# Attention in front of a sparse feed-forward: groups of 512 tokens overlapped on TensorE, loads and casts rearranged

**Trace summary.** How to read it: one execution, slowest core, us unless ns; L and a number is a source line. 1 busy time by engine, 2 the same in 40 slices (tenths; PEclk the granted TensorE clock), 3 DMA queues, 4 the chain that set the end, 5 groups by cost and what they waited for, 6 DMA issues and landing times.

```text
span 1170.6 us, 12716 instructions; the slowest of 8 cores (1159.9 to 1170.6 us)
## 1 busy us (share of the span) xinstructions
PE 1024.9 (88%) x4875; PEld 456.5 (39%) x4875; DVE 201.3 (17%) x581; ACT 278.9 (24%) x419; POOL 182.9 (16%) x229
## 2 busy tenths in 40 slices
PE   2766302999999999999999999999999999999994
PEld 0322101444444444444444444444444444444441
DVE  1365673001100110000100010002001200110542
ACT  0243201430133013301330133012310231023732
POOL 0012403020032003110320032003200311021001
PEclk9666555999999999999999999999999999999997
DMA  9696995999999999999999999999999999999981
GB/s 271 179 300 135 202 197 99 170 169 187 169 169 158 183 168 169 158 186 170 170 161 185 170 164 158 184 171 157 161 184 171 150 161 183 170 172 161 328 315 72
DMA packets 39099, 210.42 MB, mean 180 GB/s; under 512 B 4416, under 2 KB 4800, under 8 KB 22144
## 3 DMA queue, kind: packets, MB, share of 16 engines
q0 software_dynamic: 28544, 165.70, 83.9%
q1 hardware_dynamic: 9552, 42.73, 10.9%
q10 hardware_dynamic: 944, 1.17, 0.4%
HBM read 306.08 MB, written 37.75 MB: 294 GB/s over the span
## 4 chain that ended last, share of the span: by engine, by line
PE 85%; DVE 6%; DMA 3%; issue 3%; ACT 1%; POOL 0%; ACTq 0%; DVEq 0%; POOLq 0%
PE bank L586 39%; PE bank L607 38%; DMA b1f<-b 2%; PE bank L612 2%; DVE sq_scr L765 2%; PE bank L563 1%; PE bank L439 1%; ACT exT L984 1%; PE bank L456 1%; PE bank L447 1%; DMA exg<-x1bf,idx 1%; DVE ring L742 1%; DVE ring L738 1%; PE bank L518 0%; PE bank L520 0%
## 5 line engine op out<-in xcount | busy, mean ns | idle before, releaser
L586 PE MATMUL bank<-exT,ring 128*128 128x512 bf16 x2048 | 456.1, 386 | 13.0 <-ACT exT L984 12.5
L607 PE MATMUL bank<-ring,big 128*128 128x512 bf16 x2048 | 456.4, 379 | 0.0
L586 PEld LDWEIGHTS bank<-exT,ring 128*128 128x128 bf16 x2048 | 202.1, 99 | 261.3 <-issue 29.9
L607 PEld LDWEIGHTS bank<-ring,big 128*128 128x128 bf16 x2048 | 195.0, 98 | 236.1 <-issue 12.7
L995 ACT ACTIVATE big<-bank,b1f 128x512 bf16<-128x512 f32 x256 | 175.8, 687 | 287.4 <-PE bank L586 287.4
L347 POOL DMA_DIRECT2D ring<-w x128 | 73.9, 589 | 469.4 <-PE bank L586 204.3
L984 ACT ACTIVATE exT<-bank 128x1024 bf16<-128x1024 bf16 x32 | 32.5, 1023 | 457.8 <-PE bank L563 457.8
L852 DVE TENSOR_SCALAR outsb<-bank,G 128x512 f32<-128x512 f32 x56 | 42.0, 751 | 485.4 <-PE bank L612 485.4
L355 POOL DMA_INDIRECT exg<-x1bf,idx x32 | 33.2, 1036 | 149.6 <-DVE idx L835 142.0
L834 DVE COPY dg<-bank 128x20 f32<-128x20 f32 x8 | 1.4, 179 | 299.4 <-DMA x1acc<-outsb,idx 266.5
L371 POOL DMA_INDIRECT x1acc<-outsb,idx x28 | 44.5, 1588 | 8.5 <-issue 6.4
(11 more groups left out here) (162 smaller groups left out, 341.8 us busy)
## 6 DMA issues: line engine op xcount, KB each, us to landing
ring<-w POOLq DMA_DIRECT2D x128, 1024.0 KB, 32.3
big<-xT SPq DMA_DIRECT2D x4, 2048.0 KB, 13.5
ring<-x1acc SPq DMA_DIRECT2D x16, 512.0 KB, 14.5
out<-ring SPq DMA_DIRECT2D x16, 512.0 KB, 10.2
ring<-x SPq DMA_DIRECT2D x3, 2048.0 KB, 19.2
x1acc<-ring SPq DMA_DIRECT2D x3, 2048.0 KB, 11.9
x1bf<-ring POOLq DMA_DIRECT2D x3, 1024.0 KB, 14.2
outsb<-x SPq DMA_DIRECT2D x1, 2048.0 KB, 29.3
```

The costliest lines, as they stand in the source:

```text
L586: mm = tensor.matmul(bank[kk % 2][:], slot[gi % RING][:, kt, 128 * jj:128 * (jj + 1)], exT2[e % 2][:, kt * KSEL:(kt + 1) * KSEL], start=(k ...
L607: mm = tensor.matmul(PS4[sN][:], h1T(8 * q + f)[:, 128 * sN:128 * (sN + 1)], slot[gi % RING][:, f, :], start=(q == 0 and f == 0), stop=False)
```

**Timings so far.**

| what | before |
| --- | --- |
| median of 3 runs | 1169.81 us (1168.06 to 1171.84) |
| profiled execution | 1172.16 us, span of the slowest core 1170.6 us |
| TensorE busy | 1024.9 us, 88% of the span |
| VectorE busy | 201.3 us, 17% |
| ScalarE busy | 278.9 us, 24% |
| GpSimd busy | 182.9 us, 16% |
| attention, until the last probabilities are written | 139.2 us after the start |
| first product of the first expert | 202.3 us after the start |
| mean granted clock of TensorE, by core | 0.920 to 0.931 |

**Computes.**

```python
Q  = elu(x @ Wq.T) + 1;  Kf = elu(x @ Wk.T) + 1;  V = x @ Wv.T
num = einsum('bsk,bskm->bsm', Q, cumsum(Kf[..., :, None] * V[..., None, :], axis=1))
den = einsum('bsk,bsk->bs', Q, cumsum(Kf, axis=1))[..., None]
x  = layernorm(x + (num / (den + 1e-6)) @ Wo.T)
Sm = swapaxes(softmax(x @ Wg.T), 1, 2)          # 8 experts x 2048 tokens
G, I = top_k(Sm, 512)
h1 = gelu(x[I] @ W1 + b1)                       # 1024 -> 4096, per expert
y  = zeros_like(x).at[I].add(G * (h1 @ W2 + b2))
x  = layernorm(x + y)
```

**Change tried.** Five things are changed together.

1. Loads: the gate weights, the first x block in two halves, the output weights and the constants go through one queue in a new order. The step table and the bias b1 get semaphores of their own; two constants are set in place of being loaded.
2. Casts: the cast of each x block to bf16 is split into a half on VectorE and a half on GpSimd (for the first block both on VectorE).
3. Gate: in place of 8 products of 512 columns, whose four partial sums are added by a product with `sel32`, there are 32 products of 128 columns, one column group for each token block, and one transpose.
4. TensorE's order: the transposes and masks of group g + 1 come before the projection of group g, and the keys, queries and gate of group g + 2 between its four blocks. The masks of all four blocks have places of their own.
5. VectorE's and ScalarE's orders follow this; the statistics and softmax of a group come one group later.

```diff
+            def t_am(g):
+                tensor.wait_ge(s_feat, 2 * g + 2)
+                tensor.wait_ge(s_vb, g + 1)
+                tensor.wait_ge(s_part, g + 1)
+                if g > 0:
+                    tensor.wait_ge(s_kvs, g)
                 for c in range(4):
                     mm = tensor.transpose(kvt_ps[:, 128 * c:128 * (c + 1)],
                                           KVb[:, 128 * c:128 * (c + 1)], identb)
                 mm.then_inc(s_kvt, 1)
-                if g > 0:
-                    tensor.wait_ge(s_x1p, 4 * g - 1)
                 for j in range(4):
-                    n = 128 * (4 - j)
-                    if j >= 2:
-                        tensor.wait_ge(s_amb, 4 * g + j - 1)
-                    tensor.matmul(bank[3 + j % 2][:, 0:n], KVb[0:QD, 128 * j:128 * (j + 1)],
-                                  Qb[g % 2][:, 128 * j:512],
-                                  start=True, stop=True).then_inc(s_am, 1)
-                if g + 1 < NG:
-                    t_kvq(g + 1)
-                    t_gate(g + 1)
+                    mm = tensor.matmul(am_ps[j], KVb[0:QD, 128 * j:128 * (j + 1)],
+                                       Qb[g % 2][:, 128 * j:512],
+                                       start=True, stop=True)
+                mm.then_inc(s_am, 1)
...
             def t_gate(g):
                 if g > 0:
                     tensor.wait_ge(s_part, g)
+                    tensor.wait_ge(s_amb, 4 * g)
                 for kt in range(HT):
-                    r = 32 * (kt % 4)
-                    mm = tensor.matmul(bank[2][r:r + 32, :], wg_c[:, kt, :],
-                                       xTf[g % 2][:, kt, :],
-                                       start=(kt < 4), stop=(kt >= 4))
+                    for c in range(4):
+                        mm = tensor.matmul(gx_ps[32 * c:32 * (c + 1), :], wg_c[:, kt, :],
+                                           xTf[g % 2][:, kt, 128 * c:128 * (c + 1)],
+                                           start=(kt == 0), stop=(kt == HT - 1))
                 mm.then_inc(s_gx, 1)
...
+            def t_gd(g):
...
+                tensor.transpose(xt_ps, part[g % 2], identf)
                 tensor.wait_ge(s_numf, g + 1)
-                tensor.wait_ge(s_part, g + 1)
                 for c in range(4):
-                    tensor.matmul(gd_ps[:, c, :], num_f[:, 128 * c:128 * (c + 1)], gw_e[:],
-                                  start=True, stop=True)
-                    mm = tensor.matmul(xg_ps[:, c, :], part[g % 2][:, 128 * c:128 * (c + 1)],
-                                       sel32, start=True, stop=True)
+                    mm = tensor.matmul(gd_ps[:, c, :], num_f[:, 128 * c:128 * (c + 1)], gw_e[:],
+                                       start=True, stop=True)
                 mm.then_inc(s_gd, 1)
...
+            t_kv(1)
+            t_q(1)
+            t_gate(1)
+            tensor.wait_ge(s_gwe, 1)
+            tensor.wait_ge(s_woTb, 1)
+            for g in range(NG):
+                t_num(g)
+                t_gd(g)
+                if g + 1 < NG:
+                    t_am(g + 1)
                 tensor.wait_ge(s_numb, g + 1)
+                tensor.wait_ge(s_lgx, g + 1)
+                t_delta(g, 0, 0)
+                t_delta(g, 1, 5)
+                if g + 2 < NG:
+                    t_kv(g + 2)
+                    tensor.wait_ge(s_x1p, 4 * g + 2)
+                    t_delta(g, 2, 5)
+                    t_q(g + 2)
+                    tensor.wait_ge(s_x1p, 4 * g + 3)
+                    t_delta(g, 3, 5)
+                    t_gate(g + 2)
...
+            vector.wait_ge(s_cst, 32)
+            cast_lo(1)
+            masks(0)
             for g in range(NG):
...
                 if g + 1 < NG:
                     feats(g + 1)
+                if g > 0:
+                    vector.wait_ge(s_x1p, 4 * g)
+                    stats_a(g - 1)
                 vector.wait_ge(s_numf, g + 1)
                 vector.tensor_copy(num_b, num_f[0:QD, :]).then_inc(s_numb, 1)
...
+                if g > 0:
+                    stats_b(g - 1)
                 vector.wait_ge(s_gd, g + 1)
...
+                if g + 2 < NG:
+                    cast_lo(g + 2)
                 vector.wait_ge(s_xn[g], 16)
...
+                x_plus_attn(g, 0, 0)
+                x_plus_attn(g, 1, 5)
+                if g + 1 < NG:
+                    masks(g + 1)
+                x_plus_attn(g, 2, 5 if g + 2 < NG else 0)
+                x_plus_attn(g, 3, 5)
...
             scalar.dma_start(out=step_s[:].rearrange("p r k -> p (r k)"),
-                             in_=step_d).then_inc(s_cst, 16)
+                             in_=step_d).then_inc(s_step, 16)
             scalar.dma_start(out=b1f[:].rearrange("p e f -> p (e f)"),
-                             in_=b1_d).then_inc(s_wsm, 16)
...
+                             in_=b1_d).then_inc(s_b1, 16)
...
-            scalar.wait_ge(s_cst, 48)
-            exps(0)
+            scalar.wait_ge(s_init, 1)
+            exp_kv(0)
+            exp_of_q(0)
             parts(0)
...
+                else:
+                    squares(g - 1, 0)
+                    squares(g - 1, 1)
+                    if g + 1 < NG:
+                        exp_kv(g + 1)
+                    squares(g - 1, 2)
+                    if g + 1 < NG:
+                        exp_of_q(g + 1)
+                    squares(g - 1, 3)
+                    if g + 1 < NG:
+                        parts(g + 1)
                 scalar.wait_ge(s_num, g + 1)
                 scalar.activation(num_f, bank[5][0:QD + 1, :], AF.Copy).then_inc(s_numf, 1)
```

More of the change, by code:

```diff
@@ L108, in build_program @@
         woN_f = pre_f[:, 2560:3072].rearrange("p (k m) -> p k m", k=HT)
-        part = [pre_f[:, 3072 + 512 * i:3584 + 512 * i] for i in range(2)]
+        part = [pre_f[:, 3072 + 128 * i:3200 + 128 * i] for i in range(2)]
         pre_b = exg[:].rearrange("p s d -> p (s d)")
@@ L181, in build_program @@
         cb = sb("cb_s", [128, 1060], BF16)
-        cf = sb("cf_s", [128, 138])
+        cf = sb("cf_s", [128, 128])
+        cns = sb("cns", [128, 2])
         step_s = sb("step_s", [128, ROUNDS, 8], I32)
@@ L189, in build_program @@
         iota_s = cb[:, 928:1060]
[L190 to L193, removed]
+        identf = cf[:]
+        C_EPS = cns[:, 0:1]
+        C_NEG = cns[0:QD, 1:2]
         half_st = sb("half_st", [128, NCH, 12])
@@ L209, in build_program @@
         kvt_ps = bank[7][:, 0:256].bitcast(BF16)
-        gd_ps = bank[7][:, 256:292].rearrange("p (c e) -> p c e", e=9)
-        xg_ps = bank[7][:, 320:352].rearrange("p (c e) -> p c e", e=E)
+        am_ps = [bank[3][:, 0:512], bank[4][:, 0:384], bank[2][:, 128:384], bank[4][:, 384:512]]
+        gx_ps = bank[2][:, 0:128]
+        st_ps = bank[7][0:QD, 256:256 + QD + 1]
+        xt_ps = bank[1][:, 0:128]
+        xg_ps = xt_ps.rearrange("p (c m) -> p c m", m=32)[:, :, 0:E]
+        gd_ps = bank[1][:, 128:164].rearrange("p (c e) -> p c e", e=9)
+        gw_ps = bank[6][0:QD, 0:8]
+        wm_ps = bank[6][:, 32:64]
         ps_gd = bank[4][:, 0:5 * NS]
@@ L217, in build_program @@
         s_xT = [sem(f"s_xT{g}") for g in range(NG)]
+        s_xTh = sem("s_xTh")
+        s_wg = sem("s_wg")
+        s_woN = sem("s_woN")
+        s_step = sem("s_step")
+        s_b1 = sem("s_b1")
         s_xn = [sem(f"s_xn{g}") for g in range(NG)]
         s_cst = sem("s_cst")
-        s_wsm = sem("s_wsm")
         s_woT = sem("s_woT")
@@ L230, in build_program @@
         s_xTb = sem("s_xTb")
+        s_xTc = sem("s_xTc")
         s_kv = sem("s_kv")
@@ L311, in load_xn @@
                 ).then_inc(s_xn[g], 16)
+            sync.dma_start(out=wg_f.rearrange("p k e -> p (k e)"),
+                           in_=wg_d).then_inc(s_wg, 16)
             sync.dma_start(out=wkvq_f, in_=wkvq_d).then_inc(s_wkvq, 16)
-            load_xT(0)
+            for h, s_half in ((0, s_xT[0]), (1, s_xTh)):
+                sync.dma_start(
+                    out=xTf[0][:, 4 * h:4 * h + 4, :].rearrange("p k t -> p (k t)"),
+                    in_=xT_d[0, :, 2048 * h:2048 * (h + 1)]).then_inc(s_half, 16)
+            sync.dma_start(out=cb[:], in_=cb_d).then_inc(s_cst, 16)
+            sync.dma_start(out=woN_f.rearrange("p k m -> p (k m)"),
+                           in_=woN_d).then_inc(s_woN, 16)
             load_xT(1)
+            sync.dma_start(out=woT_f, in_=woT_d).then_inc(s_woT, 16)
+            sync.dma_start(out=cf[:], in_=cf_d).then_inc(s_cst, 16)
             load_xn(0)
@@ L380, in _, with cast_hi, norm @@
             b2load(1)
-            for g in range(NG):
+            def cast_hi(g):
+                gpsimd.wait_ge(s_xT[g], 16)
+                gpsimd.wait_ge(s_xTc, g)
+                if g >= 2:
+                    gpsimd.wait_ge(s_q, g - 1)
+                gpsimd.tensor_copy(xTb[g % 2][:, 4:8, :],
+                                   xTf[g % 2][:, 4:8, :]).then_inc(s_xTc, 1)
+            def norm(g):
```

(211 more changed lines are left out.)

48 lines of the change are left out of this document (12 added, 36 removed).

**Outcome.** Faster: a run takes 2.3% less time than it did.

The changed kernel is faster: the ratio to the kernel before is 0.9774 (95% interval 0.9755 to 0.9793), which on 1169.44 us is 1143.0 us. Two of its first four executions fell into a slower state of one die and are left out; the others took 1143.60 and 1143.73 us. Run again later, beside another kernel, it took 1144.34 us (ratio 0.9783, 0.9761 to 0.9805).

What follows compares the result with a forecast made beforehand. The prediction took the attention to be bound by TensorE waiting in order for VectorE and ScalarE. Savings of 10, 5.5, 9 and 0 us sum to 24.5, less about 1 for queue latency: 1146 us, range 1135 to 1159.

Steps and rivals of the forecast that it cites:

- the expert stage, which nothing in the change touches, follows the head: Expert stage after the head: its weight loads wait for TensorE, so the head's saving moves it forward nearly in full.
- queue latency: Deduction from the summed saving: about 1 us less gain for added queue latency.
- The start: Attention up to the first group's numerator: it should come at about 41 us in place of 51.26 us, minus 10.
- The middle: First to fourth numerator: overlap cuts 25.4 us to about 20 and 41.8 us to 33, minus 5.5 and minus 9.
- the second term: In the prediction, the saving between the first and fourth numerators: minus 5.5 and minus 9 us.
- The last group: Last attention group: nothing behind it to overlap with, so a saving of 0.
- the lower clock: TensorE in the attention: its own work, mostly at the lower clock, fills much of what is left, limiting the gain.
- The way to slower: Gate's short records at 0.22 us each: 14 us, about 10 to 12 more per group, ending about 1187 us; slower 0.03.

**Why the prediction was right, and where its sum was not.**

The prediction said 1146 us (1135 to 1159), faster; measured were 1143.0 and 1144.3 us. The direction and the size hold; the sum came out through terms that err both ways. That the time lies within 3 us of the forecast is in part luck: the attention gained 30.0 us and not 24.5, but the time moved by only 26.4 us. All times below are of the slowest core where nothing else is said.

- **That the expert stage, which nothing in the change touches, follows the head.** Right. The attention ended 30.0 us earlier, the first expert product came 28.7 us earlier (202.3 to 173.7 us), and the span ended 28.6 us earlier. Between the end of the attention and the first gather of tokens 1.6 us were lost (44.8 us before, 46.4 us after). The sum took off 1 us for queue latency; no run shows such a term, and why these 1.6 us were lost isn't known. The ratio over several runs makes it 26.4 us, since the profiled execution of before lay above its median.
- **The start: minus 10 us for the tables' wait, the split block and the shared casts.** Too small: the first numerator went from 51.3 to 36.2 us, minus 15.1. With the loads and their semaphores alone it went to 40.3 us, minus 10.9, so the sum had priced this one cause and nothing for the others it named; with gate, casts and split block besides it went to 37.5 us. By the medians over the eight cores the error is smaller: minus 12.3 us, of which 8.9 us with the loads alone.
- **The middle, from the first to the last numerator: minus 5.5 us for the first interval and minus 9 us for the next two, from overlap.** The first interval fell by 5.3 us, the next two together by 6.8 us. Here the second term was too large. With all parts but the new order the same intervals were 25.0 and 38.4 us, with it 20.1 and 35.0 us: the order carries 4.9 of the 5.3 us, but only half of the 6.8 us. By the medians over the cores the two terms are minus 8.4 and minus 7.0 us, so the first was too small and the second too large. The prediction took the projections between the blocks and the masks ahead as one thing. With the keys and queries put back behind the four blocks, and the masks still ahead, the kernel took 1145.25 us, which the time can't tell from 1144.34 us; the median core then ended its attention at 111.0 us in place of 108.4 us. So the masks ahead are the larger part of the overlap, and the interleaving some 3 us on most cores.
- **The last group: 0 us.** Wrong by 2.8 us. No overlap acts there: with loads, gate and casts changed and the order of before, this last part was already 18.1 us. With the gate changed alone it fell from 20.8 to 19.1 us; the products between numerator and projection, no longer alternating with four products by `sel32`, took 1.97 us in place of 3.57 us. With the loads changed alone it fell to 19.6 us, though nothing in it was changed: VectorE's last softmax steps took 0.56 and 0.19 us in place of 0.91 and 1.01 us, on all eight cores. Why they are slow in some kernels and not in others is open.
- **That TensorE would stay mostly at the lower clock.** Right: from the first numerator to the end of the attention the mean granted clock was 0.59 to 0.62 on the eight cores before and 0.62 to 0.67 after, nearer to 0.50 (1.2 GHz) than to 1.00 (2.4 GHz). TensorE was busy in 61% of that stretch before and in 67% after.
- **The way to slower: the gate's 64 short records, one after the other, at 14 us per group.** It didn't happen. 64 records took 1.88 us, the 16 before 1.85 us, because the records overlap: one lasts 273 ns, so 64 of them end to end would be 17.5 us. The Trainium skill, "TensorE: Matmul & The Clock Gate", Part 3 (The mechanism), says that products with different tile positions run at the same time in the array. The trace agrees that records overlap, and no run here tells the four column groups' share of it from that of records following each other within one group.

**The main cause.** The gain is mostly not the overlap that the change is named for. With loads, gate and casts changed and the order of before, the kernel took 1152.03 us, 17.9 us less than before; the new order, with places of their own for the four masks, took off another 7.7 us. By the medians over the eight cores the attention ended 21.9 us earlier without the new order and another 9.1 us earlier with it, 6.5 us of these with the masks ahead and nothing laid between the blocks. Of the 17.9 us the loads and their semaphores alone gave 6.5 us (the first numerator 10.9 us earlier) and the gate by token blocks alone 5.8 us by the medians, with an interval that reaches no change. The loads' part is the start: before, ScalarE stood until 30.0 us and VectorE until 31.7 us after the start at semaphores that also counted the step and bias tables, which the first group doesn't use. Their first instructions behind these semaphores, in the timeline of before:

```profile
30.00 1.28 ACT L926 ACT_TABLE_LOAD   x1 [30.00 <-DMA step_s<-step]
...
31.67 0.58 DVE L695 TENSOR_REDUCE wg_s<-ring 128x32 f32<-128x256 f32 x1 [13.56 <-DMA b1f<-b]
```

The queue's new order and the separate semaphores were not run apart; the other loads that the same semaphores counted had landed by 26.2 and 23.4 us. What the order of the engines adds is, first, that TensorE no longer waits behind VectorE's cast, softmax and statistics for the next group's masks (12.0 us of waits before, none after): with the masks ahead and nothing laid between the blocks the kernel already took 1145.25 us. Laying keys and queries between the blocks adds the rest. Moving the masks forward in VectorE's queue alone, under TensorE's old order, gave 1150.91 us, no gain beyond the intervals: 6.6 us of waits left the mask products and 6.7 us came back at the keys, which wait for the cast, and at the last numerator, which waits for an eviction on ScalarE. So VectorE alone isn't enough. The changed kernel reorders TensorE, VectorE and ScalarE and gives the four masks places of their own; which of these is needed was not split further.

**What to carry to other kernels.**

One semaphore that counts several loads makes every waiter wait for the last of them (here until 30.0 and 31.7 us): give what the first work needs its own semaphore and the front of the queue, and look in the chain for a load that the waiter doesn't read. A wait taken from one engine's queue often comes back at the next operation of the same queue (here 6.6 us off, 6.7 us on); here it went only when the orders of the other engines were moved too. Before giving an overlap the credit, run the change without it: here the small parts carried over two thirds (17.9 of 25.6 us). And read a stage on every core: the slowest core alone hid some 3 us of what the interleaving gives.

**What the runs showed of the hardware.**

A small VectorE cast took eight times as long while GpSimd cast its half of an x block. The timeline of after, first VectorE, then GpSimd:

```profile
38.31 1.57 DVE L828 CAST kv_b<-state_f 64x65 bf16<-64x65 f32 x1
```

```profile
37.81 2.02 POOL L408 CAST exT<-big 128x2048 bf16<-128x2048 f32 x1 [8.55 <-DMA big<-xT]
```

The same cast takes 0.19 us in the three later groups; here it ends as GpSimd's ends (39.88 and 39.83 us). Two other cores show the same 1.57 us, ending 0.05 to 0.06 us behind GpSimd's cast. On the other five it came only after GpSimd's cast and took 0.19 us; there the larger VectorE cast in front of it was stretched, from 0.42 us to between 1.1 and 2.1 us. The Trainium skill, "GPSIMD Engine Reference", 1. Specifications, says that GpSimd shares its interfaces to SBUF with VectorE, and names contention with some of VectorE's modes. The trace agrees, and the size here is 1.4 us of VectorE's time: the shared cast isn't free for VectorE. What it costs the kernel isn't shown; the first interval was 17.4, 19.1 and 20.1 us on the three cores and 16.4 to 19.9 us on the five.

The first interval of the changed kernel went with the clock that each core's TensorE was granted. From 46 to 56 us after the start core 4, whose interval was 16.4 us, and core 6, with 20.1 us, show (stretch and its length; busy us and instructions of TensorE, its weight loads, VectorE, ScalarE and GpSimd; granted clock; DMA share and GB/s):

```profile
46.00:56.00 10.00, 9.67 (x101) 4.99 (x99) 6.61 (x21) 6.53 (x13) 0.00 (x0) 0.91 0.97 317
```

```profile
46.00:56.00 10.00, 10.00 (x84) 3.98 (x82) 4.36 (x13) 4.16 (x8) 0.00 (x0) 0.62 0.94 312
```

In the two profiled executions of the changed kernel the five cores at 0.50 to 0.62 there took 19.3 to 20.1 us, the other eleven, at 0.74 to 0.91, took 16.3 to 19.1 us. With the keys and queries behind the blocks TensorE was busy for 7.1 to 8.7 us of these 10 us, with them between the blocks for 9.1 us or more; without them between the blocks the clock there was 0.55 to 0.70. What raised the clock on some cores and not on others isn't known.

The cores of one execution differ by more than some of the parts: core 4 of the changed kernel needed 1125.8 us, core 6 1142.0 us. The first expert product starts at 168.7 and at 173.7 us, and in the experts core 4 has the full clock (1.00, 2.4 GHz) while core 6 has a little less, core 4 first (columns as above):

```profile
400.00:600.00 200.00, 196.83 (x960) 88.93 (x959) 14.47 (x26) 49.08 (x69) 37.56 (x48) 1.00 1.02 174
```

```profile
400.00:600.00 200.00, 195.85 (x931) 88.06 (x947) 15.95 (x28) 50.11 (x70) 36.99 (x46) 0.98 1.02 170
```

What makes the clock of core 6 fall there isn't known. The metric takes the slowest core, so a gain of a few microseconds is better read from the end of the stage, on all cores, than from the time.
